# Idle TensorE given unused products, four banks and other engines' orders in the prologue of a gated cross-attention and MoE kernel

## The chip, the cores and the metric

One core of one Trainium2 chip. The time is device microseconds of one execution. Of several timed executions the median is given. Engines: PE is TensorE, DVE is VectorE, ACT is ScalarE, POOL is GpSimd, SP is SyncE, which here only issues DMAs. Times inside an execution are microseconds (us) from the start of the span.

## The reference

One block of a gated cross-attention layer with a mixture of experts, for x of 8 x 512 x 256 and a context of 8 x 512 x 192, all float32:

```python
x = x + jnp.tanh(g_xattn[0]) * _L0_xattn_ref(_layernorm(x), ctx_768, Wq, Wk, Wv, Wo, bo)      # 4 heads of 64, softmax over 512 keys
x = x + jnp.tanh(g_ffn[0]) * _L0_ffn_ref(_layernorm(x), ...)                                   # 8 experts of 1024, top 2, gelu
```

The attention takes q = LN(x) Wq.T, k = ctx Wk.T, v = ctx Wv.T, scores scaled by 1/8, softmax, the sum over v, and Wo with a bias. The router takes a second layer norm, a softmax over 8 logits and the best two. Each expert is LN, a product with w1, gelu, a product with w2.

## The kernel before

Every float32 operand is split in two float16 numbers, high (a copy rounded to float16) and low (what the rounding left out), and a product is the sum of three: high x high, high x low, low x high. So each operand needs a pass for the high and one for the low half, mostly ACT's and DVE's. The five engines each have their own program, and all order between them is written by hand with semaphores.

The work runs over 8 batches of 512 tokens. A batch's attention has 16 units (4 tiles of 128 queries, 4 heads). A unit is: scores of 128 x 512 on PE (two products of 512 columns, L961), row maximum on DVE, exponential on ACT (L832), four 128x128 turns in float32 on PE (L1045), high half on ACT (L846), low half on DVE (L1408), and twelve products of 65 columns with v on PE. Between the units lie the side steps: of the next batch the turning of the normalised x (xT0, xT1), and k, q and v in two halves each; of the batch before the output projection, the second turn, the logits and the prefix. After the last batch come the tiles of the experts, which take up half of the time and which the change doesn't touch.

For batch 0 the eight steps k0, k1, xT0, xT1, q0, q1, v0, v1 (the list FIRST) stand ahead of the loop, as a prologue. There:

- SP loads x, the context and the weights, then waits for `ln_done` and loads x of batch 1, then places k (8 DMAs, once k1's low half is there) and q (4 DMAs, once q1's is), which copy the halves to the layout that scores read. Then it loads the context of batch 1.
- ACT makes the context's high half (L771), normalises x (L810, four passes), takes tanh of the two gates (L878, L879), and takes the high half of each step. For xT0 and xT1 it also copies the bank to `rows_r` (L782), which frees the bank and lets POOL, which reads no PSUM here, make the low half.
- POOL makes the constants, the scale of the layer norm (L629 to L632), the low half of the context (L636), and the low halves of xT0 and xT1 (L685).
- DVE makes the statistics of x (L1224, L1229), splits the weights of k and q (L1251, L1253), takes the low halves of k and q (L1367) and v (L1365), splits wv behind k1, and does the statistics of x of batch 1 behind v1, then the router's weights (L1379 to L1384).
- PE waits for `const_pool`, runs FIRST in its order, then the bias product of the router (L1069), and then the scores of units 0 and 1.

A step writes bank 6 or 7 by turns (`bank_m`), and its `bank_before` is the semaphore and the count that say that the bank has been read: `side_done` is counted up by DVE after a low half of k, q or v, `turned_copied` by ACT after its copy. Batch 1's x is normalised in unit 0 of batch 0, since x_stats(1) stands at the end of DVE's prologue.

Of the kernel before, what the change touches and what calls it, by code (L numbers as in the profile page):

```python
# [16 lines left out]
ALU = mybir.AluOpType  # L17
ACT = mybir.ActivationFunctionType
# [5 lines left out]
P = 128  # L24
# [14 lines left out]
def build(nc, x, ctxT, g_xattn, g_ffn, WqT, WkT, WvT, WoT, bo, rls, rlb, rwT, rb, els, elb, w1T, b1, w2T, b2, out):  # L39
    B, S, D = x.shape  # L40
    DKV = ctxT.shape[1]
    E, _, H = w1T.shape
    HEADS, HD = 4, D // 4
    T = B * S
    NT_TOK = S // P
    DC = D // P
    KVP = DKV // 2
# [26 lines left out]
    with ExitStack() as stack:  # L74
# [36 lines left out]
        ctx_in = take(2 * S * 4).rearrange("p (c s) -> p c s", c=2)  # L111
# [55 lines left out]
        before = sb("before", [P, P], F16)  # L167
# [41 lines left out]
        bank_s = [psum[:, i, :] for i in (0, 1)]  # L209
        bank_t = [psum[:, i, :] for i in (2, 3)]  # L210
        bank_o = [psum[:, i, :] for i in (4, 5)]
        bank_m = [psum[:, i, :] for i in (6, 7)]
        bank_h = [psum[:, i, :] for i in (0, 1, 2, 3)]
        bank_y = [psum[:, i, :] for i in (4, 5)]
        bank_z = psum[:, 6, :]
# [71 lines left out]
                self.kind, self.half = name.rstrip("01"), int(name[-1]) if name[-1].isdigit() else 0  # L287
                self.bank_before, self.needs = bank_before, needs

        def numbered(names, n0, turned0, own0, hi0, kinds=TURNED):  # L290


            steps, turned, own, hi, at = [], turned0, own0, hi0, {}
            for i, name in enumerate(names):
                is_turned = name.rstrip("01") in kinds
                before = steps[i - 2] if i > 1 else None
                bank_before = (before.turned, before.k + 1) if before else (False, own0 - 1 + i)
                at[name] = (is_turned, (turned if is_turned else own) + 1)
                steps.append(Step(name, is_turned, i % 2, n0 + i, turned if is_turned else own, hi, bank_before, at.get(NEEDS.get(name))))
                turned += is_turned  # L300
                own += not is_turned
                hi += not is_turned and name.rstrip("01") not in ("out", "logits", "prefix")
            return steps


        FIRST = numbered(["k0", "k1", "xT0", "xT1", "q0", "q1", "v0", "v1"], 0, 0, 0, 0)

        LAST = {step.name: step for step in numbered(POST, 16 * B - 8, TURNED_STEPS, OWN_STEPS - 8, 8 * B - 2, ())}

# [8 lines left out]
        def wait(eng, s, n):  # L318

            if not isinstance(n, int) or n > 0:  # L320
                eng.wait_ge(s, n)
# [83 lines left out]
            return arena16[:, at:at + H]  # L405

        SMALL_LOADS = 10
        TOKENS_READY = 6

        def proj_stage(name):  # L410
# [185 lines left out]
        def _(pool):  # L596
# [37 lines left out]
            def ctx_low(b):  # L634
                pool.wait_ge(ctx_hi_done, b + 1)
                pool.tensor_tensor(ctx_lo[0:KVP], ctx_in[0:KVP], ctx_hi[0:KVP], ALU.subtract).then_inc(ctx_lo_done, 1)  # L636
# [43 lines left out]
            def turned_low(step):  # L680

                dst_hi, dst_lo = {"xT": (xT_hi, xT_lo), "zT": (zrT_hi, zrT_lo)}[step.kind]
                pool.wait_ge(turned_hi, step.k + 1)
                pool.wait_ge(turned_copied, step.k + 1)
                pool.tensor_tensor(dst_lo[:, step.half, :], turned[step.half], dst_hi[:, step.half, :], ALU.subtract).then_inc(turned_lo, 1)  # L685


            pool.wait_ge(pads_ready, 1)
            pool.dma_start(rows_dram[E * REGION:E * REGION + TILE, :].rearrange("(s p) n -> p s n", p=P), pad_rows[:, :, :]).then_inc(rows_sent, 16)
            scale_of_x(0)  # L690
            ctx_low(0)
            for step in FIRST:
                if step.turned:
                    turned_low(step)
            scale_of_x(1)
            pool.wait_ge(gates_done, 1)
            residual(0)
# [67 lines left out]
        def _(act):  # L765
# [7 lines left out]
            def side(step, b, par):  # L773

                if step.kind in ("out", "logits", "prefix"):
                    return
                act.wait_ge(side_mm, step.n + 1)
                c, src = step.half, bank_m[step.bank]
                if step.turned:
                    act.activation({"xT": xT_hi, "zT": zrT_hi}[step.kind][:, c, :], src, ACT.Copy).then_inc(turned_hi, 1)  # L780
                    wait(act, turned_lo, step.k - 1)
                    act.activation(turned[step.half], src, ACT.Copy).then_inc(turned_copied, 1)  # L782
                elif step.kind in ("oT", "zT"):
                    act.activation((oT_hi if step.kind == "oT" else zrT_hi)[:, c, :], src, ACT.Copy).then_inc(side_hi, 1)
                elif step.kind == "v":
                    act.activation(v_hi[par][:, 2 * c:2 * c + 2, :, 0:HD], src.rearrange("p (j h d) -> p j h d", j=2, h=HEADS), ACT.Copy, scale=1.0 / W_SCALE).then_inc(side_hi, 1)
                else:

                    if not (isinstance(b, int) and b == 0):
                        act.wait_ge(*((q_placed, Q_DMAS * b) if step.kind == "q" else (k_placed, K_DMAS * b)))  # L790
                    act.activation(two_hi[step.kind][:, c, :], src, ACT.Copy, scale=(QSCALE if step.kind == "q" else 1.0) / W_SCALE).then_inc(side_hi, 1)
# [14 lines left out]
            def normalise_x(b, tiles):  # L806

                act.wait_ge(x_scale_ready, b + 1)
                for j in tiles:
                    ins = act.activation(xn[:, j, :], x_in[:, j, :], ACT.Identity, bias=rs[:, 11, j:j + 1], scale=rs[:, 1, j:j + 1])  # L810
                    if j == NT_TOK - 1:
                        ins.then_inc(ln_done, 1)
# [14 lines left out]
            def exponentials(b, u):  # L827

                g, t = b * UNITS + u, u % 2
                act.wait_ge(max_done, g + 1)  # L830
                wait(act, pT_mm, g - 1)
                act.activation(prob[t], bank_s[t], ACT.Exp, bias=neg_max[:, t:t + 1]).then_inc(exp_done, 1)  # L832

            def batch(b, par):
                first, final = isinstance(b, int) and b == 0, isinstance(b, int) and b == B - 1
                for u in range(UNITS):
                    g, t = b * UNITS + u, u % 2

                    if u < UNITS - 1:
                        exponentials(b, u + 1)  # L840
                    elif not final:
                        exponentials(b + 1, 0)

                    act.wait_ge(pT_mm, g + 1)
                    wait(act, pv_mm, g - 1)
                    act.activation(pT_hi[t], bank_t[t], ACT.Copy).then_inc(pT_hi_done, 1)  # L846
                    for step in steps_of(b):
                        if step.taken == u:
                            side(step, b - 1 if step.name in POST else b + 1, 1 - par)
                    if u == AT["ctx_high"] and not final:  # L850
                        ctx_high(b + 1)
                    if first and u == 0:
                        normalise_x(1, range(NT_TOK))
                    if u in AT["x_norm"] and b + X_AHEAD < B:
                        normalise_x(b + X_AHEAD, tiles_at("x_norm", u))
                    if u in AT["z_norm"] and not first:
                        normalise_z(b - 1, tiles_at("z_norm", u))
                    for s in range(2):

                        n = b * 2 + s  # L860
                        if u == (s if final else AT["w1_high"][s]):
                            act.wait_ge(stage_scaled, n + 1)
                            act.activation(w1_hi[:, n * H:(n + 1) * H] if isinstance(n, int) else w1_hi[:, bass.ds(n * H, H)],
                                           stage[s][:, :], ACT.Copy).then_inc(stage_hi, 1)
                    if final and 0 <= u - W2_FIRST_UNIT < AFTER_EVEN:
                        w2_high(u - W2_FIRST_UNIT)
                    if u == AT["gap"] and not first:
                        gap(b - 1)
# [5 lines left out]

            ctx_high(0)
            normalise_x(0, range(NT_TOK))
            act.wait_ge(small_in, 16 * SMALL_LOADS)
            act.activation(gx[:, :], gx[:, :], ACT.Tanh).then_inc(gates_tanh, 1)  # L878
            act.activation(gf[:, :], gf[:, :], ACT.Tanh).then_inc(gates_tanh, 1)  # L879
            for step in FIRST:  # L880
                side(step, 0, 0)
            exponentials(0, 0)
            over_batches(act, batch)

# [72 lines left out]
        def _(pe):  # L957
# [8 lines left out]

            def side(step, b, par):
                dst, c, kind = bank_m[step.bank], step.half, step.kind
                from_turned, count = step.bank_before
                wait(pe, turned_copied if from_turned else side_done, count)  # L970
                if step.needs:
                    from_turned, count = step.needs
                    pe.wait_ge(turned_lo if from_turned else side_done, count)
# [74 lines left out]
            def weigh(g, u, par, b):  # L1048
# [9 lines left out]
                    pairs += three(pT_hi[t][:, keys], pT_lo[t][:, keys], v_hi[par][:, k, h, :], v_lo[par][:, k, h, :])  # L1058
                products(bank_o[j % 2][:, cols], pairs).then_inc(pv_mm, 1)

            pe.wait_ge(const_pool, 16)
            for step in FIRST:
                if step.half == 0 and step.kind in "kqv":
# [143 lines left out]
        def _(v):  # L1207
# [46 lines left out]
                                       in1=hi[:, :, :].rearrange("p c n -> p (c n)"), op0=ALU.mult, op1=ALU.subtract).then_inc(proj_lo, 1)  # L1254

            split_projection("k", wk_hi, wk_lo)
            split_projection("q", wq_hi, wq_lo)

            OF_TOKENS = [P, NT_TOK, E]
# [109 lines left out]

            for step in FIRST:  # L1370
                side(step, 0, 0)
                if step.name == "k1":
                    split_projection("v", wv_hi, wv_lo)
            for j in range(NT_TOK):
                x_stats(1, j)

            v.wait_ge(small_in, 16 * SMALL_LOADS)
            for k in range(DC):
# [330 lines left out]
```

## Time and profile before

| | us |
|---|---|
| median of 3 runs | 819.25 |
| lowest and highest | 816.61, 820.26 |
| the profiled execution | 823.07 |
| its span | 821.3 |
| first product on PE | 12.04 |
| first scores | 34.53 |

The rows below come from the page of the profile and from views of the trace: the chain of waits (what ended last, followed back), the timeline of an engine, the windows (busy time and granted clock of PE in a stretch), and the instructions of a line. A matmul's duration holds its way through the array, so durations of neighbours overlap; the pitch from start to start tells the rate. The clock of PE has two levels, 1.2 and 2.4 GHz, and a granted clock of 0.50 is the lower.

### The profile page before, as it was taken

The page shows a single profiled execution, that of the slowest core. Times are in us where ns is not written, and L with a number is a line of the kernel's source. Part 1 is how long each engine was busy: PE and PEld are TensorE (multiplying, and loading weights), DVE is VectorE, ACT ScalarE, POOL GpSimd, SP SyncE. Part 2 cuts the span into 40 slices and gives each one's busy share as a digit, 9 for nine tenths or more (in the row PEclk, how much of TensorE's full clock was granted, in tenths as well). Part 3 has the DMA queues.
Part 4 walks back from the last instruction along what each step waited for, and adds up shares of the span by engine and source line. Part 5 has one row for each costly group of instructions (what it writes and reads, how often), then busy time and mean ns, then how long its engine had stood idle before and what let it go on. Part 6 is the DMA issues. An engine that isn't in the chain of part 4 may idle for free.

```text
span 821.3 us, 22704 instructions
## 1 busy us (share of the span) xinstructions
PE 715.9 (87%) x7172; PEld 589.4 (72%) x7173; DVE 620.0 (75%) x1519; ACT 438.7 (53%) x873; POOL 375.5 (46%) x339
## 2 busy tenths in 40 slices
PE   3699989797979796667688899999999999999993
PEld 1367767676767675445477789988998989999983
DVE  3478988888888989786568877776776777777771
ACT  3388888787878785562644233343333333333330
POOL 4364647868686879525044223331313422233333
PEclk9789999999999999766899999999999999999997
DMA  6524436453636262565435223544365323323322
GB/s 179 143 73 130 130 98 151 128 150 129 154 126 155 98 191 76 170 188 168 142 79 149 46 40 51 156 98 98 43 182 113 58 47 50 51 39 51 51 27 26
DMA packets 68718, 86.89 MB, mean 106 GB/s; under 512 B 7200, under 2 KB 61728, under 8 KB 68448
## 3 DMA queue, kind: packets, MB, share of 16 engines
q1 hardware_dynamic: 55120, 67.63, 29.3%
q0 software_dynamic: 13520, 18.23, 13.1%
q8 instruction: 47, 0.77, 0.4%
q14 instruction: 31, 0.25, 0.1%
HBM read 44.25 MB, written 29.00 MB: 89 GB/s over the span
## 4 chain that ended last, share of the span: by engine, by line
PE 60%; DVE 15%; ACT 7%; issue 6%; DMA 5%; POOL 5%; DVEq 1%; SPq 0%; ACTq 0%; POOLq 0%
PE psum L961 51%; PE psum L1045 4%; PE psum L985 3%; DVE arena L1408 2%; DVE neg_max L1535 2%; POOL expert_rows L677 2%; DMA rows_r<-expert_rows 2%; ACT arena L832 2%; DMA stage<-in_w2T 2%; PE psum L1110 1%; DVE late L1581 1%; DMA acc_rows<-v_y,y_idx 1%; ACT rows_w L802 1%; DVE v_z L1564 1%; DVEq L370 1%
## 5 line engine op out<-in xcount | busy, mean ns | idle before, releaser
L961 PE MATMUL psum<-v_z,w_hi 128*128 128x256 f16 (+1 forms) x1280 | 194.5, 264 | 11.6 <-ACT late L898 6.2
L961 PE MATMUL psum<-arena,late 128*128 x1728 | 197.8, 275 | 7.2 <-DVE v_y L1607 2.7
L898 ACT ACTIVATE late<-psum,b_s 128x256 f32<-128x256 f32 (+1 forms) x320 | 124.3, 451 | 136.7 <-PE psum L961 136.2
L961 PEld LDWEIGHTS psum<-arena,late 128*128 128x128 f16 x1728 | 170.4, 99 | 29.0 <-issue 8.1
L961 PE MATMUL psum<-v_z,w_lo 128*128 128x256 f16 x512 | 140.9, 275 | 0.0
L961 PEld LDWEIGHTS psum<-v_z,w_hi 128*128 x1280 | 120.4, 99 | 26.2 <-issue 13.6
L745 POOL DMA_INDIRECT out<-v_y,y_idx x40 | 63.7, 1594 | 147.7 <-DVE v_y L1607 105.6
L745 POOL DMA_INDIRECT acc_rows<-v_y,y_idx x32 | 51.7, 1615 | 149.9 <-DVE v_y L1607 133.2
L832 ACT ACTIVATE arena<-psum,neg_max 128x512 f32<-128x512 f32 x128 | 88.5, 692 | 28.8 <-DVE neg_max L1535 28.2
L1581 DVE TENSOR_TENSOR late<-late 128x512 f16<-128x512 f32 x144 | 99.3, 693 | 4.7
L1408 DVE TENSOR_TENSOR arena<-psum,arena 128x512 f16<-128x512 f32 x128 | 87.3, 682 | 10.3 <-ACT arena L846 10.3
L1535 DVE TENSOR_REDUCE neg_max<-psum 128x1 f32<-128x512 f32 x128 | 87.2, 681 | 7.3 <-PE psum L961 5.7
L1045 PE MATMUL psum<-ident,arena 128*128 128x128 f32 x512 | 85.8, 293 | 6.6 <-ACT arena L832 6.5
L887 ACT ACTIVATE v_z<-v_z 128x512 f16<-128x512 f32 x36 | 22.7, 630 | 121.4 <-DVE v_z L1564 121.4
L1579 DVE CAST late<-late 128x512 f16<-128x512 f32 x136 | 58.5, 430 | 32.4 <-ACT late L898 27.7
L846 ACT ACTIVATE arena<-psum 128x512 f16<-128x512 f32 x128 | 77.1, 602 | 6.7 <-PE psum L1045 6.5
L961 PE MATMUL psum<-arena 128*128 128x512 f16 x256 | 80.3, 398 | 0.0
L1045 PEld LDWEIGHTS psum<-ident,arena 128*128 128x128 f32 x512 | 60.3, 150 | 10.0 <-ACT arena L832 7.0
L961 PEld LDWEIGHTS psum<-v_y,arena 128*128 128x128 f16 x768 | 33.1, 103 | 38.0 <-DVE arena L1408 25.8
L961 PE MATMUL psum<-v_y,arena 128*128 128x65 f16 x768 | 37.6, 203 | 20.4 <-DVE arena L1408 20.4
L961 PEld LDWEIGHTS psum<-v_z,w_lo 128*128 x512 | 50.7, 99 | 6.4
L1564 DVE TENSOR_SCALAR v_z<-psum,els_s,elb_s 128x256 f32<-128x256 f32 (+1 forms) x80 | 37.4, 512 | 20.7 <-issue 17.4
(229 smaller groups left out, 1169.0 us busy)
## 6 DMA issues: line engine op xcount, KB each, us to landing
arena<-arena SPq DMA_DIRECT2D x96, 128.0 KB, 2.4
rows_r<-expert_rows SPq DMA_DIRECT2D x32, 260.0 KB
stage<-in_w1T SPq DMA_DIRECT2D x16, 512.0 KB
stage<-in_w2T SPq DMA_DIRECT2D x16, 512.0 KB
arena<-in_x SPq DMA_DIRECT2D x8, 512.0 KB, 4.1
late<-in_x SPq DMA_DIRECT2D x8, 512.0 KB, 4.7
acc_rows<-late SPq DMA_DIRECT2D x8, 512.0 KB, 3.1
arena<-in_ctxT SPq DMA_DIRECT2D x8, 384.0 KB, 5.6
```

Source lines behind the costliest of these rows:

```text
L745: pool.indirect_dma_start(to, bass.IndirectOffsetOnAxis(ap=y_idx[par][:, s:s + 1], axis=0), y_out[par][:, s, :], None, compute_op=ALU.add) ...
L832: act.activation(prob[t], bank_s[t], ACT.Exp, bias=neg_max[:, t:t + 1]).then_inc(exp_done, 1)
L846: act.activation(pT_hi[t], bank_t[t], ACT.Copy).then_inc(pT_hi_done, 1)
L898: last = act.activation(hid[:, m, cols], bank_h[m][:, cols], ACT.Gelu, bias=b1_s[:, bass.ds(e * HC + 2 * m + i, 1)], scale=1.0 / W_SCALE)
L961: last = pe.matmul(dst, a, b_, start=start and i == 0, stop=stop and i == len(pairs) - 1)
L985: last = pe.transpose(dst[:, j * P:(j + 1) * P], src[:, j, c * P:(c + 1) * P], ident[:, :])
L1045: last = pe.transpose(bank_t[t][:, k * P:(k + 1) * P], prob[t][:, k * P:(k + 1) * P], ident[:, :])
L1408: v.tensor_tensor(pT_lo[t], bank_t[t], pT_hi[t], ALU.subtract).then_inc(pT_lo_done, 1)
L1535: v.tensor_reduce(neg_max[:, t:t + 1], bank_s[t], AX.X, ALU.max, negate=True).then_inc(max_done, 1)
L1564: last = v.tensor_scalar(z_aff[:, c, s * wide:(s + 1) * wide], bank[:, c * TILE + s * wide:c * TILE + (s + 1) * wide], els_s[:, col], elb_ ...
L1579: v.tensor_copy(h_hi[h][:, cols], hid[:, m, :]).then_inc(h_hi_done, 1)
L1581: v.tensor_tensor(h_lo[h][:, cols], hid[:, m, :], h_hi[h][:, cols], ALU.subtract).then_inc(h_lo_done, 1)
```

## The change

Six edits, all but the first in what is executed ahead of the batch loop:

1. `bank_m` has four entries; FIRST is numbered over four banks (6, 7, 4, 5), the batches over two as before. A step that follows a turned step in FIRST waits for `turned_lo`. The batches' counts of `turned_copied` are lowered by two, since FIRST doesn't count it any more.
2. PE runs 110 products of `ones` with `ones`, 128 x 128, into a bank that nobody reads before it is written again, as soon as DVE has written `ones`.
3. The low half of context 0 goes from POOL to DVE, between the splits of wk and wq.
4. The low halves of xT0 and xT1 go from POOL to DVE, read from PSUM; ACT's copies to `rows_r` go for these two.
5. DVE splits wv behind xT1 and not behind k1, and does x_stats(1) right there, ahead of the low halves of q and v.
6. ACT normalises x of batch 1 ahead of the first exponential and not in unit 0, and takes the two tanh behind xT1.

```diff
-        bank_m = [psum[:, i, :] for i in (6, 7)]
+        bank_m = [psum[:, i, :] for i in (6, 7, 4, 5)]
...
-        def numbered(names, n0, turned0, own0, hi0, kinds=TURNED):
+        def numbered(names, n0, turned0, own0, hi0, kinds=TURNED, banks=2):
...
-                before = steps[i - 2] if i > 1 else None
-                bank_before = (before.turned, before.k + 1) if before else (False, own0 - 1 + i)
+                before = steps[i - banks] if i >= banks else None
+                bank_before = (side_done, own0 - 1 + i)
+                if before:
+                    bank_before = (side_done, before.k + 1) if not before.turned else (turned_lo, before.k + 1) if n0 == 0 else (turned_copied, before.k - 1)
+                elif n0 == 0:
+                    bank_before = (side_done, 0)
...
-        FIRST = numbered(["k0", "k1", "xT0", "xT1", "q0", "q1", "v0", "v1"], 0, 0, 0, 0)
+        FIRST = numbered(["k0", "k1", "xT0", "xT1", "q0", "q1", "v0", "v1"], 0, 0, 0, 0, banks=4)
...
@@ POOL
-                pool.wait_ge(turned_copied, step.k + 1)
+                pool.wait_ge(turned_copied, step.k - 1)
...
-            ctx_low(0)
-            for step in FIRST:
-                if step.turned:
-                    turned_low(step)
@@ ACT
+                    if step in FIRST:
+                        return
                     wait(act, turned_lo, step.k - 1)
                     act.activation(turned[step.half], src, ACT.Copy).then_inc(turned_copied, 1)
...
-                    if first and u == 0:
-                        normalise_x(1, range(NT_TOK))
...
-            act.wait_ge(small_in, 16 * SMALL_LOADS)
-            act.activation(gx[:, :], gx[:, :], ACT.Tanh).then_inc(gates_tanh, 1)
-            act.activation(gf[:, :], gf[:, :], ACT.Tanh).then_inc(gates_tanh, 1)
             for step in FIRST:
                 side(step, 0, 0)
+                if step.name == "xT1":
+                    act.wait_ge(small_in, 16 * SMALL_LOADS)
+                    act.activation(gx[:, :], gx[:, :], ACT.Tanh).then_inc(gates_tanh, 1)
+                    act.activation(gf[:, :], gf[:, :], ACT.Tanh).then_inc(gates_tanh, 1)
+            normalise_x(1, range(NT_TOK))
             exponentials(0, 0)
@@ PE
-                from_turned, count = step.bank_before
-                wait(pe, turned_copied if from_turned else side_done, count)
+                wait(pe, *step.bank_before)
...
+            pe.wait_ge(dve, 1)
+            for _ in range(WARMING):
+                pe.matmul(bank_t[0][:, 0:P], ones[:, :], ones[:, :], start=True, stop=True)
             pe.wait_ge(const_pool, 16)
@@ DVE
             split_projection("k", wk_hi, wk_lo)
+            v.wait_ge(ctx_hi_done, 1)
+            v.tensor_tensor(ctx_lo[0:KVP], ctx_in[0:KVP], ctx_hi[0:KVP], ALU.subtract).then_inc(ctx_lo_done, 1)
             split_projection("q", wq_hi, wq_lo)
...
             for step in FIRST:
                 side(step, 0, 0)
-                if step.name == "k1":
+                if step.turned:
+                    v.wait_ge(turned_hi, step.k + 1)
+                    v.tensor_tensor(xT_lo[:, step.half, :], bank_m[step.bank], xT_hi[:, step.half, :], ALU.subtract).then_inc(turned_lo, 1)
+                if step.name == "xT1":
                     split_projection("v", wv_hi, wv_lo)
-            for j in range(NT_TOK):
-                x_stats(1, j)
+                    for j in range(NT_TOK):
+                        x_stats(1, j)
```

## Rows read from the trace of the kernel before

**Rows 1.** The page: busy time, share of the span, instructions of each engine.
```profile
PE 715.9 (87%) x7172; PEld 589.4 (72%) x7173; DVE 620.0 (75%) x1519; ACT 438.7 (53%) x873; POOL 375.5 (46%) x339
```

**Rows 2.** The chain of waits, 0 to 36: start us, us, what.
```profile
6.49 0.39 DVE mv L1229 x4
...
9.83 2.08 POOL arena L636
...
12.04 5.29 PE psum L961 x12
...
17.99 0.70 DVE arena L1367
...
21.12 1.16 POOL arena L685
...
26.64 2.84 PE psum L961 x24
...
29.49 0.61 ACT v_z L786
...
30.73 1.41 DVE stats L1224 x4
```

**Rows 3.** Timeline of PE: start us, us, what, [idle before <-releaser].
```profile
22.41 4.14 PE L961 MATMUL psum<-arena,wqo 128*128 128x512 f16 x12 [2.56 <-POOL arena L685]
...
33.65 1.02 PE L1069 MATMUL psum<-rw_raw,rlb_bc 128*128 128x8 f32 x4 [4.20 <-DVE rw_lo L1384]
...
34.53 1.87 PE L961 MATMUL psum<-arena 128*128 128x512 f16 x4
...
42.39 1.11 PE L1045 MATMUL psum<-ident,arena 128*128 128x128 f32 x4 [0.95 <-ACT arena L832]
...
44.15 1.06 PE L985 MATMUL psum<-ident,late 128*128 128x128 f32 x4
...
45.00 0.87 PE L961 MATMUL psum<-v_z,arena 128*128 128x65 f16 x12
```

**Rows 4.** Windows: stretch, length, PE busy, granted clock, DMA share, GB/s.
```profile
12.00:14.00 2.00, 1.96 (x5) 1.00 1.09 360
...
32.00:32.20 0.20, 0.00 (x0) 0.74 0.98 143
...
45.60:45.80 0.20, 0.20 (x6) 0.63 0.00 0
...
378.00:378.50 0.50, 0.24 (x2) 0.50 0.37 133
...
383.50:384.00 0.50, 0.50 (x6) 0.83 0.04 8
...
158.00:158.50 0.50, 0.50 (x4) 0.61 0.00 0
```

**Rows 5.** Timeline of DVE, 0 to 9.
```profile
0.89 0.17 DVE L1209 MEMSET ones<- 128x128 f16 x1 [0.77 <-PEq L1699]
...
7.49 0.72 DVE L1253 SCALAR_TENSOR_TENSOR wk_lo<-stage,wk_hi 96x512 f16<-96x512 f32 x1
```

**Rows 6.** Timeline of PE at a boundary between batches.
```profile
155.04 1.09 PE L985 MATMUL psum<-ident,late 128*128 128x128 f32 x4 [1.68 <-DVE late L1545]
```

**Rows 7.** Instructions of two lines: duration ns min/median/max, first and last start.
```profile
L1435 DVE SCALAR_TENSOR_TENSOR arena<-stage,arena x16: 1214/1226/1487, 336.7 to 404.9; 128x1024 f16<-128x1024 f32 x16
...
L631 POOL TENSOR_TENSOR rs<-rs,half x8: 1036/1037/1537, 7.9 to 264.8; 128x4 f32<-128x4 f32 x8
```

**Rows 8.** Timeline of ACT.
```profile
9.86 2.07 ACT L810 ACTIVATE late<-arena,rs 128x256 f32<-128x256 f32 x4 [2.35 <-POOL rs L632]
...
39.70 2.06 ACT L810 ACTIVATE late<-arena,rs 128x256 f32<-128x256 f32 x4
```

**Rows 9.** Loads and copies into the arena, 10 to 36: landing; timeline of SP.
```profile
DMA to landing us min/median/max: 2.3/2.3/4.5
...
28.00 2.55 SPq L505 DMA_DIRECT2D arena<-arena  x4
```

More of the change, by code:

```diff
@@ L295, in numbered @@
                 is_turned = name.rstrip("01") in kinds
-                before = steps[i - 2] if i > 1 else None
-                bank_before = (before.turned, before.k + 1) if before else (False, own0 - 1 + i)
+                before = steps[i - banks] if i >= banks else None
[4 more added lines that the diff above has]
+                    bank_before = (side_done, 0)
                 at[name] = (is_turned, (turned if is_turned else own) + 1)
-                steps.append(Step(name, is_turned, i % 2, n0 + i, turned if is_turned else own, hi, bank_before, at.get(NEEDS.get(name))))
+                steps.append(Step(name, is_turned, i % banks, n0 + i, turned if is_turned else own, hi, bank_before, at.get(NEEDS.get(name))))
                 turned += is_turned
@@ L407, in build @@
         SMALL_LOADS = 10
+        WARMING = 110
         TOKENS_READY = 6
```

## The prediction

> **What bounds the kernel now.** The page comes first: PE is busy for 87% of the span [rows 1]. The edit touches only what lies ahead of the batch loop, so I went on to the chain of waits of the first 60 us [rows 2]. There it is a relay: POOL makes the low half of the context until 11.91, PE runs k0 and k1, POOL makes the low half of turned x until 22.28, PE runs q and v, then DVE does the statistics of x of batch 1 and the router weights, and only then come the bias product and the first scores, at 34.53. PE idles 12.04 us, 2.56 us and 4.20 us on the way [rows 2, 3]. After unit 2 the chain is mostly PE, so a us taken off the prologue is a us off the whole if the loads shift along, and they do: each waits on a semaphore of this prologue.
>
> The third thing to read is PE's speed. k's twelve products of 512 columns take 5.29 us, 0.427 us each and a tail [rows 2]: the lower level of the clock, 1.2 GHz. q's twelve of the same width take 4.14 us, so the clock rose within them. v's 24 of 256 columns take 2.84 us, 0.11 us each with a tail: the upper level. The first scores are slow again, four in 1.87 us [rows 3], and the granted clock stands at 0.50 from about 32.1 to 45.75 [rows 4].
>
> **The prologue after the change, step by step**, on the span's clock.
>
> *Unused products.* 110 products of 128 columns start when DVE has written ones, 0.89 + 0.17 = 1.06 [rows 5]. By the two rates above one costs 0.107 us slow and 0.055 us fast. How soon does dense work lift the clock? From 378.26 until 383.67, and from 155.04 until 158.4 [rows 4, 6]: 5.4 and 3.4 us. With 3.4 us, 32 slow and 78 fast ones end at 1.06 + 3.4 + 4.3 = 8.8; with 5.4 us, 50 slow and 60 fast ones end at 9.8. I take 9.3.
>
> *Low part of context on DVE.* wk_lo ends at 8.21 [rows 5], after ACT's high part. A DVE pass over 1024 columns with two operands in SBUF takes 1.226 us in the median [rows 7], so the low part ends at 9.45, against 11.91 on POOL. wq's split moves behind it and ends at 10.6; q wants it far later. k0 starts at 9.5 and not at 12.04; dummies that end at 9.8 cost 0.3 us of that.
>
> A price next to this is POOL's power step for the scale of x: 1.54 us here beside DVE, 1.04 us in the median [rows 7]. It has two-operand passes of DVE beside it before and after the edit, so I leave normalise_x(0) at 9.86 to 11.93 [rows 8]. The Trainium skill speaks against putting this pass on DVE ("VectorE: DVE Perf Modes", "Two Vector instructions with no wait between them"): a DVE instruction with two SBUF inputs reads through an interface that it shares with GpSimd. By that rule a further POOL step could stretch, by at most another 0.5 us, and with it all that follows; the trace agrees with its direction, with 1.54 against 1.04.
>
> *Four banks.* k0 and k1 run at the upper clock, 12 x 0.215 us, to 12.1. xT0 and xT1 no longer wait for the low halves of k0 and k1. A slow turn of four costs 0.85 us (44.15 to 45.00 [rows 3]), a fast one half, so xT1 ends at 13.0 with its tail. ACT, free at 11.93, takes k0, k1, xT0, xT1 one behind the other, 0.60 us a pass [rows 2] and 0.50 us from start to start: the last ends at 14.05.
>
> *Low part of turned x on DVE.* Gone are ACT's two copies to rows_r and POOL's two passes, the second of them in the chain, 21.12 to 22.28 [rows 2]. DVE takes k0, k1, xT0, xT1 at 0.70 us a pass [rows 2], 0.62 from start to start, from 12.6 to 15.15. q starts at 15.2 and not at 22.41, with PE's gap before it at 2.1 us. q takes 2.6 us fast, to 17.8, and v 2.7 us, to 20.5.
>
> *Statistics moved.* DVE splits wv (1.15 us, as wk's), then does x_stats(1), ahead of q's low halves. That adds a wait on the load of x, and behind it queue q0's and q1's low halves, and behind these the placing of q. The load is issued at 12.0 as before; the slowest landing is 4.5 us [rows 9], so 16.5. The statistics take 1.41 + 0.15 + 0.39 = 1.95 us [rows 2] and end at 18.5. q's low halves end at 19.85, 0.55 us later than without this wait. v's low halves, behind v1 at 20.5 and ACT's 0.6 us, end at 21.9. From 30.73 to 33.65 statistics and router weights took 2.92 us together, so the weights take 0.97 us: the bias product starts at 22.9.
>
> *Placing q.* Its four DMAs took 2.55 us to issue, 0.65 from start to start, and land 2.3 us after their issue in the median [rows 9]. From 19.95 the last is issued at 21.9 and landed at 24.2. This is later than the bias product, so the placing becomes the last wait, and the first scores start at 24.3: 34.53 - 24.3 = **10.2 us** earlier. k's eight DMAs, from 13.95 on, are out by 19.3 and cost q nothing.
>
> *normalise_x(1) ahead of the first exponential.* From the statistics at 6.88 to ACT's start at 9.86 it took POOL 3.0 us [rows 2, 8], so 21.5 here, and ACT's pass takes 2.06 us: done at 23.6, before the first exponential (about 25.9), hidden. It used to stand in unit 0, at 39.70 [rows 8], and PE idled 0.95 us ahead of turn 2 [rows 3]. That goes: **0.95 us**. The tanh pair moves behind xT1, into a gap of ACT: nothing. With the low clock on for some 11 us of these units (34.53 to 45.75), denser work may lift it about 1 us sooner, worth half of that: **0.5 us**, my estimate from those two rows; none and the 2 us by which the turns move closer are its ends.
>
> Sum: 10.2 + 0.95 + 0.5 = 11.7 us. Against the profiled execution (823.07, a span of 821.3) that makes 811.4; against the median of 819.25 it makes **807.5 us**, my forecast.
>
> **The rivals.**
> A, the likeliest, is the sum. It can spread. PE's gap of 2.1 us ahead of q may cost the clock, since it had fallen by 155.04 after 1.68 us of idling [rows 6]; q and v would then be slow for up to 5 us, 2.5 us more: 810. And that boundary is one of three between batches that met the clock so; each costs half of 3.4 us, 1.7 us. Shifted by 12 us they may fall otherwise: plus or minus 3 us.
>
> B, the clock survives from v to the scores. Between 20.5 and 26.3 PE has only the bias product and two scores, some 1.3 us in 5.8, and before the edit the clock fell 2.6 us after v, so I doubt it. If it holds, the units that ran at 0.50 until 45.75 become bound by ACT and DVE: of their 11.2 us some 3.5 more go, 804.
>
> C, the dummies don't lift the clock ahead of k0. k's 5.29 us of dense work did not, by its durations, although the granted clock reads 1.00 there [rows 4]. If they stay slow, they end at 1.06 + 110 x 0.107 = 12.85, k0 starts 0.8 us later than before, q at 21.2 and the scores at 31.4; with 0.95 us in the units that is 4 us, 815. The Trainium skill ("TensorE: Matmul & The Clock Gate", "What's actually happening") says that the throttled state is the default and that activity releases it. On that the durations of the trace agree, 0.427 us a product in k; the granted clock of 1.00 beside them does not.
>
> D, slower: the dummies themselves hold up k0. If a product of 128 columns with a weight load of its own had the pitch of the slow 128x128 turns, 0.213 us [rows 3], they would end at 24.5, and k0, with all that follows in 14.8 us less 1.1 for x already loaded, would give the first scores at 38.2: 3.7 us later, less 1.45 in the units, 821.5. It decides from a pitch of 0.19 us, a k0 at 22.2. Against it: twelve 128x65 products, each with its weight load, take 0.87 us even at the low clock, 0.07 us each [rows 3].
>
> **How the numbers follow.** A 0.62, B 0.17, C 0.10, D 0.03, and 0.08 for a gain that is eaten later, by up to 8 us, where the clock falls at more boundaries than now. Leaving out 2 in 10, the range runs from B with a lucky boundary, 802, to between A with a slow q and C, 813.5. A measurement of this kernel can't tell less than 0.5%, 4.1 us, from no change. Faster by over that: A, B and part of the rest, 0.87. Within: most of C, D at that pitch and some of what is eaten, 0.09. Slower by over it: D at a higher pitch, or a loss further on, 0.04.
>
> **What would show it.** k0's first product at 9.5 (C 12.9, D above 22) and its pitch of 0.215; q0 at 15.2; the statistics at 16.5, released by the load of x; the first score at 24.3 behind a placing DMA; the granted clock there at 0.50 or 1.00 (A or B); no idle of PE ahead of turn 2. The forecast is wrong if x lands late (each us is a us), if the dummies end past 9.5, or if the first scores come 10 us sooner and the end doesn't.

## The result, and the profile after

| | before | changed |
|---|---|---|
| median of 4 runs each, us | 819.75 | 810.88 |
| lowest and highest | 816.61, 824.68 | 807.02, 814.03 |
| ratio of the two | | 0.9888, 95% interval 0.9854 to 0.9922 |
| span of the profiled execution | 821.3 | 812.1 |
| first scores | 34.53 | 25.74 |
| turn 5 of batch 0 (unit 5's turn on PE) | 49.00 | 40.03 |

The kernel is faster by 1.1%, 8.9 us, where 11.7 us and a time of 807.5 us were forecast. The second measurement (e10 below, 6 runs of the changed kernel against 11 of the one before) gave 811.15 against 820.68, a ratio of 0.9881, 0.9851 to 0.9911. What is missing against the forecast is lost in the first 30 us: the first scores came 8.8 us sooner and not 10.2, and turn 5 came 9.0 us sooner and not 11.7. The span lost 9.2 us, so what the prologue gained reached the end.

The page, busy time as in [rows 1]:

```profile
PE 718.8 (89%) x7282; PEld 594.4 (73%) x7283; DVE 625.5 (77%) x1522; ACT 438.2 (54%) x871; POOL 370.9 (46%) x336
```

The chain of waits, 0 to 50, of the changed kernel (start us, us, what), which answers to [rows 2]:

```profile
7.60 2.50 POOL rs L636
...
10.50 2.07 ACT late L813 x4
...
13.09 1.29 DVE arena L1374 x2
14.38 1.21 DVE arena L1381 x2
...
15.72 6.79 PE psum L964 x36
...
25.54 2.60 issue
```

POOL's passes over the context and over turned x are gone from it. New are POOL's power step at its full 2.50 us and, at 25.54, 2.60 us of "issue", time for which the chain finds no releaser: it lies within DVE's split of wo, as the timelines show. PE's timeline, for [rows 3]:

```profile
1.11 8.12 PE L1065 MATMUL psum<-ones 128*128 128x128 f16 x110 [1.11 <-DVE one L1215]
9.33 0.59 PE L964 MATMUL psum<-arena,wk_hi 96*128 96x512 f16 x2
...
12.63 1.09 PE L987 MATMUL psum<-ident,late 128*128 128x128 f32 x8 [0.55 <-ACT late L813]
15.72 4.15 PE L964 MATMUL psum<-arena,wqo 128*128 128x512 f16 x12 [2.00 <-DVE arena L1381]
...
24.87 0.61 PE L1074 MATMUL psum<-rw_raw,rlb_bc 128*128 128x8 f32 x4 [2.38 <-DVE rw_lo L1394]
25.74 1.87 PE L964 MATMUL psum<-arena 128*128 128x512 f16 x4 [0.26 <-DMA arena<-arena]
29.76 1.08 PE L1047 MATMUL psum<-ident,arena 128*128 128x128 f32 x4 [2.16 <-ACT arena L835]
...
33.87 1.10 PE L1047 MATMUL psum<-ident,arena 128*128 128x128 f32 x4
...
40.03 0.66 PE L1047 MATMUL psum<-ident,arena 128*128 128x128 f32 x4 [0.29 <-ACT arena L835]
```

The unused products end at 9.2 and k0 starts at 9.33 with the fast pitch, two products in 0.59 us. PE idles 0.55 us for the normalised x and 2.00 us ahead of q, and q takes 4.15 us, not 2.6. The scores wait for a placing DMA, as forecast, but 4.02 us lie between them and turn 0, where it was 37.14 - 34.53 = 2.61 us before. The windows of PE (stretch, length, busy, granted clock, DMA share, GB/s) show where the clock was down, for [rows 4]:

```profile
15.00:16.00 1.00, 0.28 (x1) 0.59 0.82 280
18.00:19.00 1.00, 1.00 (x5) 0.71 0.92 206
25.00:26.00 1.00, 0.74 (x5) 0.71 0.90 244
35.00:36.00 1.00, 1.00 (x6) 0.67 0.06 16
```

It fell ahead of q, at 15.2, and rose at 18.6; it fell again at 25.4, just ahead of the first scores, and rose only at 35.7 (a window of 1 us with a mean of 0.71 has 0.58 us of the low level). DVE and POOL, for [rows 5, 7, 9]:

```profile
7.97 1.21 DVE L1263 TENSOR_TENSOR arena<-arena 96x1024 f16<-96x1024 f32 x1
...
16.55 1.39 DVE L1229 BATCH_NORM_STATS2 stats<-arena 128x6 f32<-128x256 f32 x4
...
25.51 2.71 DVE L1258 SCALAR_TENSOR_TENSOR wqo<-stage,wqo 128x512 f16<-128x512 f32 x1
```

```profile
7.60 2.49 POOL L636 TENSOR_TENSOR rs<-rs,half 128x4 f32<-128x4 f32 x1 [0.18 <-POOL rs L635]
...
25.22 2.46 POOL L646 TENSOR_TENSOR late<-late,tanh_bo 128x1024 f32<-128x1024 f32 x1 [4.58 <-DVE tanh_bo L1397]
```

The split of wo took 2.71 us; its like took 0.69 us. POOL's addition to x2 (2.46 us) began 0.29 us ahead of it and ended at 27.68. POOL's power step ran from 7.60 to 10.09, beside wk_lo and the low half of the context on DVE.

### The profile page after: what moved, and what is told of

Its sections match the earlier page's. It is cut to its first block, busy times and chain, and to the rows that moved or that the text cites. A ratio compares the mean times of both kernels' runs of the same rounds, so it can differ in the third digit from the quotient of the medians.

```text
span 812.1 us, 22918 instructions
## 1 busy us (share of the span) xinstructions
PE 718.8 (89%) x7282; PEld 594.4 (73%) x7283; DVE 625.5 (77%) x1522; ACT 438.2 (54%) x871; POOL 370.9 (46%) x336
## 4 chain that ended last, share of the span: by engine, by line
PE 56%; DVE 16%; ACT 7%; issue 7%; DMA 7%; POOL 5%; DVEq 1%; SPq 0%; ACTq 0%; POOLq 0%
PE psum L964 48%; PE psum L1047 4%; PE psum L987 3%; DMA stage<-in_w2T 2%; DVE arena L1418 2%; DVE neg_max L1545 2%; POOL expert_rows L682 2%; DMA acc_rows<-v_y,y_idx 2%; DMA rows_r<-expert_rows 2%; ACT arena L835 2%; PE psum L1115 1%; DVE arena L1445 1%; DVE late L1591 1%; ACT rows_w L805 1%; DVE v_z L1574 1%
```

## The experiments

Three things were to be told apart: what each edit carries, whether the clock's fall ahead of q comes from the gap, and whether the split of wo was held by POOL. The landmarks are times on the span's clock of one profiled execution each. How far they move by luck alone is seen in the changed kernel's two profiles, the rows "changed" and e10: 1.5 us at the first scores, 3.1 us at turn 5. So a smaller difference between two rows is not an edit's by itself; what an edit did is read from the durations and waits of its own stage. All twelve in one table; "rest" is the span less turn 5.

| run | q's 12 products | first scores | split of wo | turn 5 | span | rest |
|---|---|---|---|---|---|---|
| before | 4.14 | 34.53 | 0.69 | 49.00 | 821.3 | 772.3 |
| changed | 4.15 | 25.74 | 2.71 | 40.03 | 812.1 | 772.1 |
| e10, the same again | 2.75 | 24.24 | 2.71 | 36.92 | 808.8 | 771.9 |
| e1, no unused products | 2.75 | 26.07 | 2.72 | 40.08 | 812.4 | 772.3 |
| e2, context on POOL | 2.75 | 27.43 | 2.71 | 41.42 | 812.4 | 771.0 |
| e3, addition to x2 later | 2.75 | 24.00 | 0.69 | 35.19 | 809.5 | 774.3 |
| e4, products ahead of q | 2.75 | 24.68 | 2.71 | 38.07 | 811.7 | 773.6 |
| e5, two banks | 4.67 | 27.82 | 2.71 | 41.11 | 815.1 | 774.0 |
| e6, turned low half on POOL | 5.28 | 28.07 | 2.71 | 41.87 | 816.7 | 774.8 |
| e7, statistics, normalising back | 2.75 | 25.50 | 0.69 | 38.68 | 809.3 | 770.6 |
| e8, normalising back | 2.75 | 24.49 | 2.71 | 40.68 | 813.5 | 772.8 |
| e9, all gaps filled, addition later | 2.75 | 25.49 | 0.69 | 35.83 | 810.5 | 774.7 |
| e11, no unused, addition later | 4.44 | 27.22 | 0.69 | 39.28 | 813.3 | 774.0 |
| e12, 200 unused products | 2.75 | 29.29 | 2.71 | 41.69 | 809.9 | 768.2 |

**e1: without the unused products.**

```diff
-        WARMING = 110
+        WARMING = 0
```

> The changed kernel without its 110 unused products. Theory (they lift the clock for k): k0 still starts at 9.3 to 9.5, since the low half of the context releases it, but k's twelve products take 0.427 us each instead of 0.215, 5.1 us instead of 2.6, q0 starts at about 17.8 instead of 15.7 and the first scores at about 27.9 instead of 25.7. Rival (k's own dense work lifts the clock within k): k takes under 4 us and the scores move by less than 1 us.

Timeline of PE:

```profile
9.48 1.01 PE L964 MATMUL psum<-arena,wk_hi 96*128 96x512 f16 x2 [9.48 <-DVE arena L1263]
...
17.45 2.75 PE L964 MATMUL psum<-arena,wqo 128*128 128x512 f16 x12 [1.68 <-DVE arena L1381]
...
26.07 1.87 PE L964 MATMUL psum<-arena 128*128 128x512 f16 x4
```

k was slow, as the theory had it: from 9.48 to 14.55, 5.1 us against 2.6. But q0 started only 1.7 us later and q was fast here, so the first scores came 0.33 us after those of the first profile, and turn 5 at 40.08 against 40.03. Against e10, the changed kernel with a fast q, the scores are 1.8 us later and turn 5 is 3.2 us later. So the unused products do what they should for k, and k's work, without them, lifts the clock for q. That is one profile; in e11, also without them, the clock rose within k and fell again in the gap of 1.82 us ahead of q, which took 4.44 us. What the unused products are worth at the end depends on whether the clock holds until q.

**e2: the low half of the context on POOL again.**

```diff
-            v.wait_ge(ctx_hi_done, 1)
-            v.tensor_tensor(ctx_lo[0:KVP], ctx_in[0:KVP], ctx_hi[0:KVP], ALU.subtract).then_inc(ctx_lo_done, 1)
...
             scale_of_x(0)
+            ctx_low(0)
             scale_of_x(1)
```

> The changed kernel with the low half of context 0 back on POOL. Theory (k0 is released by this pass, and DVE's two-operand pass is what stretched POOL's power step from 1.54 to 2.49 us): the power step takes 1.5 us again, normalise_x(0) starts at 9.8 instead of 10.5, k0 starts at 11.9 instead of 9.3, and the first scores come 2.0 us later, at 27.7. Rival (the power step's length has nothing to do with this pass): it stays at 2.5 us, k0 starts at 12.8, scores at 28.5.

```profile
11.79 0.59 PE L965 MATMUL psum<-arena,wk_hi 96*128 96x512 f16 x2 [2.06 <-POOL arena L641]
...
13.33 1.06 PE L965 MATMUL psum<-arena,wk_hi 96*128 96x512 f16 x2
...
18.80 2.75 PE L965 MATMUL psum<-arena,wqo 128*128 128x512 f16 x12 [1.70 <-DVE arena L1380]
```

Timeline of POOL:

```profile
7.63 1.20 POOL L636 TENSOR_TENSOR rs<-rs,half 128x4 f32<-128x4 f32 x1 [0.18 <-POOL rs L635]
```

k0 at 11.79, 2.5 us later, released by POOL, and the clock fell within k (the second row is slow: two products take 1.06 us and not 0.59). The scores came 1.7 us later than in the changed kernel's first profile, which had a slow q, and 3.2 us later than in e10, which has as fast a q; the slow part of k is in both figures, so the theory's 2.0 us is not settled more closely. The power step took 1.20 us. It took 2.34 to 2.54 us in eight of the twelve executions with the pass on DVE, and 1.05 to 1.35 in the other four, so the pass makes the long step possible and doesn't force it. The ends say what held it. In all eight long ones the step ended 0.89 to 0.92 us behind the end of the context pass (10.09 against 7.97 + 1.21 = 9.18 in the changed kernel); in e6, e7 and e10 it ended 0.90 to 0.91 us behind the end of wk's low pass instead, while the context pass ran. e10, DVE and then POOL:

```profile
7.35 0.69 DVE L1258 SCALAR_TENSOR_TENSOR wk_lo<-stage,wk_hi 96x512 f16<-96x512 f32 x1
```

```profile
7.60 1.35 POOL L636 TENSOR_TENSOR rs<-rs,half 128x4 f32<-128x4 f32 x1 [0.18 <-POOL rs L635]
```

What picks the one or the other stays open: e10 and the changed kernel's first profile have DVE's passes and the start of POOL's step at the same times within 0.01 us, with 1.35 and 2.49.

**e3: POOL's addition to x2 behind the split of wo.**

```diff
             pool.wait_ge(gates_done, 1)
+            pool.wait_ge(proj_lo, 4)
             residual(0)
```

> The changed kernel, with POOL's addition to x2 made to wait until DVE has split wo. Theory (the split of wo, 2.71 us instead of 0.69, was held by POOL's two-operand pass of 2.46 us beside it): the split takes 0.7 us, the first row maximum starts at about 26.8 instead of 28.2 and the first turn at 28.3 instead of 29.8; turn 5 comes 1 to 1.5 us sooner, at 38.8. Rival (something else held the split, a wait or an instruction that was fetched late): it still takes over 2 us and turn 0 stays at 29.8.

Timeline of DVE, then of PE:

```profile
23.79 0.69 DVE L1259 SCALAR_TENSOR_TENSOR wqo<-stage,wqo 128x512 f16<-128x512 f32 x1
```

```profile
15.40 2.75 PE L965 MATMUL psum<-arena,wqo 128*128 128x512 f16 x12 [1.83 <-DVE arena L1382]
...
26.19 1.09 PE L1048 MATMUL psum<-ident,arena 128*128 128x128 f32 x4 [1.17 <-ACT arena L836]
```

The split takes 0.69 us, so it was held by POOL. Between scores and turn 0 lie 2.19 us instead of 4.02. Over all profiles this stretch is 3.15 to 4.41 us in the nine with a split of 2.71 us and 2.19 to 2.61 us in the five with one of 0.69. Turn 5, at 35.19, came 4.8 us sooner, more than the 1 to 1.5 us expected: in this execution q was fast as well, after a gap of 1.83 us, and with less idling the low clock lasted only from 25.6 to 29.0. Against e10, with its fast q, it is 1.7 us, near the 1 to 1.5 us, though less than two profiles of one kernel differ by.

**e4: unused products ahead of q.**

```diff
             for step in FIRST:
+                if step.name == "q0":
+                    for _ in range(28):
+                        pe.matmul(bank_t[0][:, 0:P], ones[:, :], ones[:, :], start=True, stop=True)
```

> The changed kernel with 28 more unused products, some 1.6 us of them, in PE's gap between xT1 and q0. Theory (idling for 2.0 us cost the clock there): the clock stays up, q takes 2.6 us instead of 4.15, and the first scores start at 24.4 instead of 25.7. Rival (the clock falls there for another reason, such as the turns ahead of the gap, or unused products don't hold it): q takes 4 us or more and the scores stay at 25.7 or move back.

```profile
13.71 1.73 PE L1070 MATMUL psum<-ones 128*128 128x128 f16 x28
15.88 2.75 PE L964 MATMUL psum<-arena,wqo 128*128 128x512 f16 x12 [0.43 <-DVE arena L1384]
...
24.68 1.02 PE L964 MATMUL psum<-arena 128*128 128x512 f16 x4 [0.45 <-DMA arena<-arena]
```

q is fast at 2.75 us and the scores come 1.06 us sooner. That fits the theory and does not prove that the gap did it: e1, e2, e3, e7, e8, e10 and e12 had a fast q after gaps of 1.7 to 2.0 us without any products in them. The gap makes the fall possible, and it came in one of the two profiles of the changed kernel.

**e5 and e6: two banks; the turned low half as before.**

```diff
-        FIRST = numbered(["k0", "k1", "xT0", "xT1", "q0", "q1", "v0", "v1"], 0, 0, 0, 0, banks=4)
+        FIRST = numbered(["k0", "k1", "xT0", "xT1", "q0", "q1", "v0", "v1"], 0, 0, 0, 0, banks=2)
```

> The changed kernel with FIRST over two banks instead of four. Theory (the banks are a small part): xT0 has to wait for k0's low half at 13.75 instead of starting at 12.63, xT1 for k1's at 14.4; xT1's low half ends at 16.3 instead of 15.6, and q0 starts at about 16.3, 0.6 us later, the first scores 0.6 us later. Rival (four banks are what carries the prologue): q0 starts 1.5 us later or more.

```profile
14.07 1.72 PE L987 MATMUL psum<-ident,late 128*128 128x128 f32 x8 [1.76 <-DVE arena L1374]
17.29 4.67 PE L964 MATMUL psum<-arena,wqo 128*128 128x512 f16 x12 [1.50 <-DVE arena L1381]
```

xT0 waits until 14.07 for k0's low half; the clock fell behind the new gap of 1.76 us, so that the eight turns took 1.72 us instead of 1.09, and q0 started 1.6 us later. That is the rival's number, but 0.2 us of it are an x that was normalised later (at 10.73 and not 10.50) and up to 0.6 us are the slow turns. Some 0.7 us are left for the banks' own wait, near the theory's 0.6. Where the gap costs the clock, as here, two banks cost more than that.

```diff
             scale_of_x(0)
+            for step in FIRST:
+                if step.turned:
+                    turned_low(step)
             scale_of_x(1)
...
-                    if step in FIRST:
-                        return
...
-                if step.turned:
-                    v.wait_ge(turned_hi, step.k + 1)
-                    v.tensor_tensor(xT_lo[:, step.half, :], bank_m[step.bank], xT_hi[:, step.half, :], ALU.subtract).then_inc(turned_lo, 1)
```

> The changed kernel with the low halves of xT0 and xT1 as before: ACT copies each bank to SBUF, POOL subtracts. Theory: ACT takes 0.5 us more for each, POOL 1.2 us a pass, so xT1's low half ends at 17.0 instead of 15.6, q0 starts 1.4 us later and so do the first scores. Rival (DVE, relieved of 1.2 us, splits wv and does the statistics sooner and gives it back): the first scores move by less than 0.5 us.

```profile
16.92 5.28 PE L965 MATMUL psum<-arena,wqo 128*128 128x512 f16 x12 [3.80 <-POOL arena L690]
```

With normalise_x at 9.65 the fair comparison is e10 (9.61, q0 at 14.82): q0 2.1 us later where the theory had 1.4, a gap of 3.8 us, and all of q slow. The rival fell: the scores are 3.8 us behind e10's, a part of which is the slow q.

**e7 and e8: the statistics and the normalising of batch 1 back.** e8 moves only the normalising, e7 the statistics too.

```diff
-            normalise_x(1, range(NT_TOK))
             exponentials(0, 0)
...
+                    if first and u == 0:
+                        normalise_x(1, range(NT_TOK))
...
-                    for j in range(NT_TOK):
-                        x_stats(1, j)
+            for j in range(NT_TOK):
+                x_stats(1, j)
```

> The changed kernel with the statistics of x of batch 1 behind v's low halves and its normalising in unit 0, both as before. Theory: DVE's 1.95 us of statistics stand in front of the router weights again, so the bias product starts at 26.8 instead of 24.9 and the scores at 27.7 to 27.9 instead of 25.7; ACT's pass delays turn 2 by about 1 us more; turn 5 at 42.5 to 43 instead of 40.0. Rival (q's placing is last anyway, so the statistics are hidden on either side): the scores stay within 0.5 us.

Timeline of DVE, then of POOL:

```profile
21.71 1.40 DVE L1230 BATCH_NORM_STATS2 stats<-arena 128x6 f32<-128x256 f32 x4
...
25.27 0.69 DVE L1259 SCALAR_TENSOR_TENSOR wqo<-stage,wqo 128x512 f16<-128x512 f32 x1
```

```profile
25.97 2.34 POOL L646 TENSOR_TENSOR late<-late,tanh_bo 128x1024 f32<-128x1024 f32 x1
```

The theory missed: the scores came at 25.50, and turn 5 at 38.68, ahead of the changed kernel's first profile and 1.8 us behind e10's. The rival's number came out against the first profile, but not for its reason: with q fast, as in e10, the scores would be at 24.24, so the statistics in front of the router weights do cost 1.3 us. What neither foresaw is that the split of wo takes 0.69 us again. POOL, which makes the scale of x behind the statistics, comes to the addition to x2 only at 25.97, when the split has ended, as it did at 35.00 before the change. So it is the moved statistics that put POOL's pass beside the split, which costs DVE 2 us and the stretch from scores to turn 0 0.6 us (3.22 in e10 against 2.61 here) to 1.4 us (4.02 in the first profile). e3 keeps the moved statistics and the free split: turn 5 at 35.19 against 38.68 is 3.5 us for the moved statistics and normalising together, a part of it by a clock that rose sooner.

> The changed kernel with only the normalising of x of batch 1 back in unit 0. Theory: scores at 25.7 as in the changed kernel, turn 2 about 1 us later, turn 5 at 40.9 to 41. Rival (the units are bound by PE at the low clock and hide ACT's 2.06 us): turn 5 within 0.3 us of 40.0.

```profile
33.75 1.11 PE L1048 MATMUL psum<-ident,arena 128*128 128x128 f32 x4 [0.95 <-ACT arena L835]
```

PE's 0.95 us ahead of turn 2 are back. Turn 5 is at 40.68, near what the theory said from the first profile, but 3.8 us behind e10's, which has as fast a q. The clock stayed low through turn 3 here, so the size of this part alone is not settled. The later places of the two tanh and of wv's split were not taken back by themselves, so no run shows what they are worth.

**e9, e10, e11: five rounds each.** e9 has the edits of e3 and e4, and more unused products:

```diff
+            unused(32)
             pe.wait_ge(router_ready, 1)
...
             scores(0, 1, 0)
+            unused(16)
```

> The changed kernel with POOL's addition to x2 behind the split of wo, and unused products in three more gaps of PE: 28 ahead of q0, 32 behind v1, 16 behind the first two scores. Theory (the prologue lost some 5 us to a clock that fell and to the pass that stood in DVE's way): q in 2.6 to 2.8 us, the split in 0.7 us, clock at 1.00 until the units, turn 5 at 34.5 to 35 instead of 40.0. Of these 5 us the stretch around 350 may eat up to half, so 805 to 808. Rival (the stretch from 300 to 420 absorbs what the prologue gains, because its low clock comes and goes by itself): turn 5 as said, but the time within 1.5 us of the changed kernel's.

> The changed kernel itself, next to the others of this job. Theory: 808 to 812, some 9 us less than before, with turn 5 between 38 and 40, as the clock falls ahead of q or doesn't. Rival (the first measurement was a lucky one): under 5 us less than before.

> The changed kernel without any unused products, and with POOL's addition to x2 behind the split of wo. Theory: k slow (5.1 us), q fast, split in 0.7 us: turn 5 at about 37.5 to 38, so 2 us less than the changed kernel with its products, 808 to 809. Rival (the unused products are worth their 2.5 us of k after all): 811 or more.

PE in e9, then in e10:

```profile
21.15 1.95 PE L1067 MATMUL psum<-ones 128*128 128x128 f16 x32
...
25.49 1.02 PE L965 MATMUL psum<-arena 128*128 128x512 f16 x4 [1.19 <-DMA arena<-arena]
```

```profile
14.82 2.75 PE L964 MATMUL psum<-arena,wqo 128*128 128x512 f16 x12 [1.88 <-DVE arena L1381]
...
24.24 1.27 PE L964 MATMUL psum<-arena 128*128 128x512 f16 x4 [1.06 <-DMA arena<-arena]
...
36.92 0.66 PE L1047 MATMUL psum<-ident,arena 128*128 128x128 f32 x4 [0.28 <-ACT arena L835]
```

| | median of 6, us | ratio to before (820.68) | interval |
|---|---|---|---|
| e9 | 810.54 | 0.9875 | 0.9841 to 0.9910 |
| e10 | 811.15 | 0.9881 | 0.9851 to 0.9911 |
| e11 | 809.26 | 0.9863 | 0.9831 to 0.9895 |

e9 held the clock at 1.00 through the whole prologue and had turn 5 at 35.83, 1.1 us ahead of e10, with the placing of q last by 1.19 us. Its theory was right on q and the split and missed turn 5 by 0.8 us and the time, 810.54 against 805 to 808; the rival's number, within 1.5 us of the changed kernel's, came out. e10's time is as its theory said, its turn 5 came 1.1 us sooner. e11, with no unused products and a slow k and q, had turn 5 at 39.28, 1.3 us behind its theory and 3.5 us later than e9, and yet a median within 0.3 us of the theory's. The times of the three don't tell them apart: the intervals overlap almost wholly, and the medians stand the other way round. So no version here is shown to beat the changed kernel, and neither are its unused products shown to be worth anything at the end.

**e12: 200 unused products.**

```diff
-        WARMING = 110
+        WARMING = 200
```

> The changed kernel with 200 unused products instead of 110, which measures what they cost once they are in the way. Theory: at the upper clock one costs 0.0555 us, so 90 more end at 14.2 instead of 9.2; k0 starts at 14.3, but it no longer waits for the context and xT0 no longer waits for the normalised x (0.55 us), so q0 starts at 19.0 to 19.4 instead of 14.8 to 15.7 and turn 5 at 42 to 44. Rival (a product of 128 columns with its weight load has a pitch of 0.1 us or more even at the upper clock): k0 starts at 18 or later.

```profile
1.11 13.40 PE L1065 MATMUL psum<-ones 128*128 128x128 f16 x200 [1.11 <-DVE one L1215]
14.35 0.60 PE L964 MATMUL psum<-arena,wk_hi 96*128 96x512 f16 x2
```

Ninety more move k0 from 9.33 to 14.35, 0.056 us each, and at that pitch 71 of them started between 10 and 14 us. The rival fell. Turn 5 came at 41.69, 4.8 us behind e10's. Yet its span was 809.9. The window of PE from 50 to 300, of e12 and then of the changed kernel:

```profile
50.00:300.00 250.00, 225.02 (x2677) 1.00 0.51 140
```

```profile
50.00:300.00 250.00, 226.52 (x2651) 0.98 0.49 138
```

In e12 the clock never fell at a boundary between batches up to 300; 0.02 of 250 us at half rate is 10 us of low clock, and so up to 5 us. In windows of 10 us the granted clock dips at three boundaries in e10 and at five in e9 up to there, where the rest is 771.9 and 774.7 us. The rest behind turn 5 lies between 768.2 and 774.8 us over the executions in the table, and nothing here shows that the prologue sets it. That spread is larger than most single edits here.

## Why the forecast held, and where it missed

811 lies in 802 to 813.5, and the case was A with a slow q, for the sum at least. A had that case at 810, but with 2.5 us for the slow q, which cost some 1.1 us; that other losses took up the remainder is luck. By its steps, with the first profile of the changed kernel:

- **Unused products**: end at 9.23 against 9.3. Held. C and D fell: k's pitch is 0.215 us, an unused product costs 0.056 us (e12), far from D's 0.19.
- **Context on DVE, k0 at 9.5**: 9.33. The price for POOL's power step was put at 0.5 us at most; it went from 1.54 to 2.49 us, and ACT started at 10.50 rather than 9.86 although the statistics ended 0.22 us sooner, so 0.86 us. In e10 it took 1.35 us, and ACT started at 9.61. The rule of the Trainium skill ("VectorE: DVE Perf Modes", "Two Vector instructions with no wait between them"), that a DVE instruction with two SBUF inputs reads through an interface shared with GpSimd, agrees with the 2.49 us here and with the 2.71 us of the split of wo.
- **q at 15.2, to 17.8**: 15.72, to about 19.7, since the clock fell in the gap. The gap's 2.1 us were seen (2.00), the fall was priced at up to 2.5 us more and left out of the likeliest sum. It came in one of the two profiles.
- **Statistics at 16.5**: 16.55. DVE came just then in this profile; in e10 it stood 0.88 us for the load.
- **First scores, 10.2 us sooner**: 8.8. The last wait was the placing of q, as said. Of the 1.4 us missing some 1.1 are the slow q: e4, with as long a power step and a fast q, has its scores at 24.68. The other 0.4 come with the late normalising: e10, with neither, has them at 24.24, against the 24.3 of the forecast.
- **From the scores to turn 0, no change**: this is the step that failed. "Statistics moved" and "normalise_x(1) ahead of the first exponential" followed POOL's scale chain to the sooner, but not what stands behind it on POOL, the addition to x2. It now starts as soon as the gates are done, 0.29 us ahead of the split of wo on DVE, which it holds for 2 us. 4.02 us instead of 2.61: another 1.4 us. e3 and e7 show it from two sides.
- **0.95 + 0.5 us in the units**: from turn 0 to turn 5 it took 10.27 us and not 11.86, 1.59 us. Held in the sum, in this profile; in the nine others that normalise ahead of the first exponential and have no unused products among the units it took 9.0 to 10.0 us, as the low clock ended sooner or later.
- **The whole gain reaches the end**: 9.0 us at turn 5, 9.2 us in the span. The variation at the boundaries, put at plus or minus 3 us, is a rest of 768.2 to 774.8 us; that the two rests compared here, 772.3 and 772.1, are alike is luck. What carries this step is the medians, 8.9 and 9.5 us.

11.7 - 1.4 - 1.4 + 0.1 = 9.0 us. B fell: the clock went down at 25.4, ahead of the scores, and in e10 at 24.9, within them. In e9 it stayed up, with products in each gap, and from the first scores to turn 5 it took 10.3 us there against 14.3. These 4 us hold the freed split too, and most of them came in e3 already, with the split free and the clock low only from 25.6 to 29.0: 11.2 us. And the time of e9 can't be told from the changed kernel's.

## What to carry to other kernels

When a step is moved forward on one engine, follow the queue of the engine that waits for it one instruction further: what is then free to start sooner may stand beside a pass that it holds. Two passes over two SBUF tensors, one on DVE and one on POOL, should not be left to meet on a critical chain. And keep two scales apart: landmarks of one profile tell what an edit does in its stage, but where the clock falls by luck later on, an edit worth 1 to 2 us can't be told from the end time with a handful of runs.

## What the runs showed of the hardware

- A DVE pass with two SBUF operands that met a running POOL pass over two SBUF tensors took 2.71 us instead of 0.69, in all nine profiles where POOL's pass stood ahead of it, and ended about 0.5 us behind POOL's. The other way, POOL's step of 4 elements a partition took 2.34 to 2.54 us beside DVE's passes, against 1.04 alone, in eight of twelve, and then ended 0.89 to 0.92 us behind the DVE pass that it had met.
- The 110 dense products of 128 columns took 7.74 to 9.17 us over the profiles, so that the clock rose from 1.2 to 2.4 GHz some 3 to 6 us after their start, an estimate from these durations with 0.107 us a product below and 0.056 us above. Ahead of q the clock fell with a gap of 2.00 us in the changed kernel and not with one of 1.88 us in e10, the same code; in the other runs with gaps of 1.7 to 2.0 us there it fell in one (e11) and stayed in six. In e9's one profile, with unused products in the gaps, it stayed up to unit 5.
